# A conditional transformer stack on 8 cores: loads, projections and attention of block 0 re-ordered

### What does this kernel compute?

```python
def rmsnorm(x, w):
    return x * jax.lax.rsqrt(jnp.mean(x * x, axis=-1, keepdims=True) + EPS) * w
def film(x, cond, w, b):
    ss = cond @ w + b                      # w: 256 x 512
    scale, shift = jnp.split(ss, 2, axis=-1)
    return x * (1.0 + scale[:, None, :]) + shift[:, None, :]
h = film(rmsnorm(x, norm1_w), cond, film1_w, film1_b)
Q = h @ q_w + q_b
K = h @ k_w + k_b
V = h @ v_w + v_b
scores = jnp.einsum('bnd,bmd->bnm', Q, K) * D ** (-0.5)
attn = jax.nn.softmax(scores, axis=-1)
out = jnp.einsum('bnm,bmd->bnd', attn, V)
x = x_in + (out @ proj_w + proj_b)
h = film(rmsnorm(x, norm2_w), cond, film2_w, film2_b)
h = jax.nn.gelu(h @ mlp_w1 + mlp_b1, approximate=False) @ mlp_w2 + mlp_b2
return x_in + h
```

### What does the change do?

- `x` is loaded ahead of `ada_first`. `ada_first` and `w_qkv` are loaded in parts: the first 512 conditioning columns, then (behind the small loads) the key columns, the other 512 conditioning columns, the query columns, the value columns. Three issues are added.
- The conditioning of the first norm and that of the second are two passes of products, copies and turns; the copies move from VectorE to ScalarE.
- ScalarE multiplies the query weights by D ** -0.5 before it rounds them. Each key and query part then has one ScalarE pass (high part, with the bias); VectorE forms the low part from PSUM in two instructions, `(ps + bias) - hi`, where it had one on the biased PSUM.
- The projection of the second chunk's values goes from before the scores to behind the first two score tiles; transposes, scores and values of the attention are re-ordered, and the transposes of the second norm go ahead of the last output projection.
- The constant products at the start are 23, 3 in place of 16, 8, and those between the transposes (3 twice) go.

```diff
@@ -67,7 +67,8 @@
 ADA_AT = [0, 8, 20, 32]
 NADA = sum(ADA_TILES)
 
-ADA_FIRST = [(0, 0), (0, 512)]
+ADA_FIRST, ADA_SECOND = [(0, 0)], [(0, 512)]
+HALF_ADA = 512
 ADA_REST = [(1 if c < 6 else 2, P * ADA_TILES[0] + 512 * c) for c in range(7)]
 HEAD_SCALE = HD ** -0.5
@@ -100,7 +101,7 @@
 STEPS = U + LEAD + LAGV
 EXTRA_AT = tuple(LEAD + n for n in (1, 5, 9, 13, 21, 29))
 NORM_AT = 3
-WARM = (16, 8, 3, 3, 1, 0, 8, 5)
+WARM = (23, 3, 5, 3, 1, 0, 8, 5)
 WARM_NORM = {1: 7, 2: 3, LAST: 3}
 WARM_PEAKS = {1: 1, 2: 9}
 WARM_SHIFT = 5
@@ -233,6 +234,7 @@
         h_lo = sb("h_lo", [P, 2, DT, NC], F32R)
         v32_at = top[0]
         v32 = sb("v32", [P, CT, D])
+        film_rows = sb_at(v32_at, "film_rows", [P, 1, N])
         low32 = sb_at(v32_at, "low32", [P, 2, NC])
         rows = sb("rows", [P, NROW, D])
         gates_at = top[0]
...
@@ -306,6 +308,12 @@
         def group(l, gg):
             return (l - 1) * 2 * G + gg + 1
 
+        def part_bias(l, at, t):
+
+            if l == 0 and at == 2:
+                return vec[:, VEC_AT["kb0"] + t:VEC_AT["kb0"] + t + 1]
+            return qk_par[:, l // 2, at + 1, t:t + 1]
+
         def hidden_no(l, c, f):
             return FT * (seq(l, c) - 1) + f + 1
@@ -404,12 +412,15 @@
         @block.sync
         def _(sp):
             sp.dma_start(cond_col[:], cond_in).then_inc(S["ld_cond"], 16)
-            sp.dma_start(ada_first[:], ada_w[:, :, 0:P * ADA_TILES[0]]).then_inc(S["ld_ada0"], 16)
             sp.dma_start(x[:], x_in).then_inc(S["ld_x"], 16)
+            sp.dma_start(ada_first[:, :, 0:HALF_ADA], ada_w[:, :, 0:HALF_ADA]).then_inc(S["ld_ada0"], 16)
             sp.dma_start(ident[:], identity).then_inc(S["ld_first"], 16)
             sp.dma_start(ada_bias[:], ada_b).then_inc(S["ld_first"], 16)
             sp.dma_start(vec[:], vecs).then_inc(S["ld_first"], 16)
-            sp.dma_start(w_qkv[:], wqkv[0]).then_inc(S["ld_wqkv"], 16)
+            sp.dma_start(w_qkv[:, :, D:2 * D], wqkv[0][:, :, D:2 * D]).then_inc(S["ld_wk"], 16)
+            sp.dma_start(ada_first[:, :, HALF_ADA:], ada_w[:, :, HALF_ADA:P * ADA_TILES[0]]).then_inc(S["ld_ada1"], 16)
+            sp.dma_start(w_qkv[:, :, 0:D], wqkv[0][:, :, 0:D]).then_inc(S["ld_wq"], 16)
+            sp.dma_start(w_qkv[:, :, 2 * D:], wqkv[0][:, :, 2 * D:]).then_inc(S["ld_wqkv"], 16)
             sp.dma_start(w_1[:], w1[0]).then_inc(S["ld_w1"], 16)
             sp.dma_start(rows[:], rows_in.broadcast_to([P, NROW, D])).then_inc(S["ld_rows"], 16)
             sp.dma_start(w_o[:, 0:DT, :], wo0).then_inc(S["ld_wo"], 16)
...
@@ -700,13 +711,13 @@
                                   weights[:, t, col - at:col - at + N], start=(t == 0), stop=(t == DT - 1))
                 last.then_inc(S["ada_summed"], 1)
 
-            def turn_conditioning(parts, banks, done):
+            def turn_conditioning(parts, banks, done, kept=ada_rows):
 
                 pe.wait_ge(S["ada_kept"], done)
                 for c in range(0, len(parts), GH):
                     m = Q4 * min(GH, len(parts) - c)
                     for k in range(NT):
-                        last = turn(ps[:, banks[c // GH], P * k:P * k + m], ada_rows[0:m, c // GH, P * k:P * (k + 1)], ident[0:m, 0:m])
+                        last = turn(ps[:, banks[c // GH], P * k:P * k + m], kept[0:m, c // GH, P * k:P * (k + 1)], ident[0:m, 0:m])
                 last.then_inc(S["ada_turned"], 1)
 
             def gate(bank, part, half):
@@ -803,23 +814,24 @@
                 last.then_inc(S["o0_summed"], 1)
 
             def attention0():
-                pe.wait_ge(S["q_split"], seq(0, 1))
                 pe.wait_ge(S["k_split"], seq(0, 1))
                 scores0(0)
+                pe.wait_ge(S["ada_biased"], 2)
                 scores0(1)
+                project_v(0, 1)
+                pe.wait_ge(S["q_split"], seq(0, 1))
+                turn0(0)
+                turn0(1)
+                scores0(2)
                 pe.wait_ge(S["v_stored"], seq(0, 1))
-                turn0(0)
-                scores0(2)
-                turn0(1)
+                values0(0)
                 scores0(3)
-                values0(0)
                 turn0(2)
+                proj(0, 0)
                 turn0(3)
-                proj(0, 0)
                 values0(1)
-
+                turn_normed(0, 1, 0)
                 proj(0, 1)
-                turn_normed(0, 1, 0)
                 pe.wait_ge(S["cond_formed"], 2)
                 pe.wait_ge(S["ld_ada"], 16)
...
@@ -1127,16 +1139,19 @@
             pe.wait_ge(S["cond_formed"], 1)
             pe.wait_ge(S["ld_ada0"], 16)
             conditioning(ADA_FIRST, ada_first, 0, (TS[0],))
+            pe.wait_ge(S["ld_first"], 16 * 3)
+            turn_normed(0, 0, 0)
             keep_warm(OB, WARM[1])
-            pe.wait_ge(S["ld_first"], 16 * 3)
             turn_conditioning(ADA_FIRST, (TS[1],), 1)
-            for c in range(2):
-                turn_normed(0, 0, c)
-                keep_warm(OB, WARM[2])
-            for c in range(2):
-                project_k(0, c)
-                project_q(0, c)
-                project_v(0, c)
+            turn_normed(0, 0, 1)
+            pe.wait_ge(S["ld_ada1"], 16)
+            conditioning(ADA_SECOND, ada_first, 0, (PK[0],))
+            project_k(0, 0)
+            turn_conditioning(ADA_SECOND, (PK[1],), 2, film_rows)
+            project_q(0, 0)
+            project_v(0, 0)
+            project_k(0, 1)
+            project_q(0, 1)
             attention0()
             mlp(0, 0)
             mlp(0, 1)
@@ -1181,8 +1196,8 @@
             def affine(l, dst, at, bank):
 
                 for t in range(DT):
-                    last = A(dst[:, t, :], ps[:, bank, NC * t:NC * (t + 1)], ACT.Identity, scale=qk_par[:, l // 2, at, t:t + 1],
-                             bias=qk_par[:, l // 2, at + 1, t:t + 1])
+                    scale = 1.0 if l == 0 else qk_par[:, l // 2, at, t:t + 1]
+                    last = A(dst[:, t, :], ps[:, bank, NC * t:NC * (t + 1)], ACT.Identity, scale=scale, bias=part_bias(l, at, t))
                 return last
 
             def round_part(l, c, at, bank, which, scale):
...
@@ -1204,7 +1217,7 @@
 
             def bias_part(l, at, bank, which):
 
-                if l in (0, 2):
+                if l == 2:
                     affine(l, ps[:, bank, :].rearrange("p (t n) -> p t n", t=DT), at, bank).then_inc(S[which + "_biased"], 1)
 
             def round_k(l, c):
@@ -1335,22 +1348,39 @@
             A(cond[:, 0, :, 0:1], cond_col[:].unsqueeze(2), ACT.Identity).then_inc(S["cond_formed"], 1)
             A(cond[:, 1, :, 0:1], cond_col[:].unsqueeze(2), ACT.Silu)
             A(cond[:, 2, :, 0:1], cond_col[:].unsqueeze(2), ACT.Gelu_apprx_tanh).then_inc(S["cond_formed"], 1)
+            act.wait_ge(S["ld_first"], 16 * 3)
+            A(qk_par[:, 0, 1, :], vec[:, VEC_AT["qb0"]:VEC_AT["qb0"] + DT], ACT.Identity, scale=D ** -0.5).then_inc(S["qb_scaled"], 1)
+            act.wait_ge(S["ada_summed"], 1)
+            A(ada_rows[0:Q4, 0, :], ps[0:Q4, TS[0], :], ACT.Identity).then_inc(S["ada_kept"], 1)
+
+            def round_weights(k):
+                A(wqkv_hi[:, :, D * k:D * (k + 1)], w_qkv[:, :, D * k:D * (k + 1)], ACT.Identity).then_inc(S["wqkv_rounded"], 1)
+
+            act.wait_ge(S["ld_wk"], 16)
+            round_weights(1)
+            round_normed(0, 0, 0)
+            act.wait_ge(S["ld_wq"], 16)
+
+            A(w_qkv[:, :, 0:D], w_qkv[:, :, 0:D], ACT.Identity, scale=D ** -0.5).then_inc(S["wq_scaled"], 1)
+            act.wait_ge(S["wq_scaled"], 1)
+            round_weights(0)
+            act.wait_ge(S["ada_summed"], 2)
+            A(film_rows[0:Q4, 0, :], ps[0:Q4, PK[0], :], ACT.Identity).then_inc(S["ada_kept"], 1)
             act.wait_ge(S["ld_wqkv"], 16)
-            for k in (1, 0, 2):
-                A(wqkv_hi[:, :, D * k:D * (k + 1)], w_qkv[:, :, D * k:D * (k + 1)], ACT.Identity).then_inc(S["wqkv_rounded"], 1)
-            for c in range(2):
-                round_normed(0, 0, c)
-            for c in range(2):
-                round_k(0, c)
-                round_q(0, c)
-                bias_q(0, c)
+            round_weights(2)
+            round_normed(0, 0, 1)
+            act.wait_ge(S["qb_scaled"], 1)
+            round_k(0, 0)
+            round_q(0, 0)
+            round_k(0, 1)
+            round_q(0, 1)
             exp0(0)
             exp0(1)
             copy0(0)
+            copy0(1)
             exp0(2)
-            copy0(1)
+            out0(0)
             exp0(3)
-            out0(0)
             copy0(2)
             copy0(3)
             out0(1)
@@ -1417,18 +1447,17 @@
             A1, B1, A2, B2 = range(4)
 
             def first_params():
-                s0 = D ** -0.5
                 bias_ada(ADA_FIRST, (TS[1],), 0, 1)
 
-                STT(out=par[:, 0, A1, :], in0=mod(0, 0), scalar=1.0, in1=v("n1w0"), op0=ALU.add, op1=ALU.mult)
-                V.tensor_copy(par[:, 0, B1, :], mod(0, 1))
```

(61 more changed lines are left out.)

### What does the profiler show before the change?

One profiled execution on the slowest core, in us unless ns is written; L12 is line 12 of the kernel. 1 busy time (PEld: TensorE's weight loads), 2 busy tenths in 40 slices (PEclk: granted clock), 3 DMA queues, 4 the chain that ended last, 5 costly groups with the idle time before them and its releaser, 6 DMA issues. The chain is left out here.

```text
span 385.9 us, 7410 instructions; the slowest of 8 cores (381.5 to 385.9 us)
## 1 busy us (share of the span) xinstructions
PE 353.7 (92%) x2766; PEld 287.9 (75%) x2766; DVE 261.0 (68%) x615; ACT 214.5 (56%) x448; POOL 161.8 (42%) x250
## 2 busy tenths in 40 slices
PE   6797999898999999998998899999999998899986
PEld 6595868797876766597997777766699986555776
DVE  0664268856989875468577998875377539999542
ACT  4175243442575667664471676668745328889162
POOL 2299464500069104825120268007552246995020
PEclk9899999999999999999998999999999998999999
DMA  6999219954443100000076352000000296000000
GB/s 152 319 325 303 90 14 213 215 109 122 135 158 144 56 3 0 2 0 3 3 170 130 86 212 84 2 3 2 2 7 0 52 249 214 3 2 0 2 3 27
DMA packets 14376, 34.88 MB, mean 90 GB/s; under 512 B 1802, under 2 KB 10731, under 8 KB 12284
## 3 DMA queue, kind: packets, MB, share of 16 engines
q1 hardware_dynamic: 13716, 33.82, 31.9%
q10 hardware_dynamic: 624, 0.59, 0.7%
HBM read 26.60 MB, written 0.28 MB: 70 GB/s over the span
## 5 line engine op out<-in xcount | busy, mean ns | idle before, releaser
L1260 ACT ACTIVATE probsT<-ps 128x512 f32<-128x512 f32 x128 | 73.7, 600 | 36.6 <-PE ps L897 33.0
L536 POOL TENSOR_TENSOR rstd<-veps,neg_half 128x2 f32<-128x2 f32 x15 | 10.5, 703 | 134.2 <-DVE veps L1485 115.3
L897 PE MATMUL ps<-q_ring,k_ring 128*128 128x256 f32 x256 | 55.0, 298 | 2.1 <-ACT probsT L1260 1.8
L897 PEld LDWEIGHTS ps<-q_ring,k_ring 128*128 128x128 f32 x256 | 41.9, 189 | 13.1 <-ACT probsT L1260 7.3
L1616 DVE TENSOR_REDUCE neg_max<-ps 128x1 f32<-128x512 f32 x64 | 41.5, 683 | 9.9 <-PE ps L847 9.4
L566 POOL TENSOR_TENSOR w_lo<-w,w_hi 128x256 fp32r<-128x256 f32 x64 | 46.8, 765 | 0.0
L1606 DVE TENSOR_REDUCE neg_part<-ps 128x2 f32<-128x512 f32 x64 | 40.0, 682 | 6.5 <-PE ps L839 6.5
L1320 ACT ACTIVATE hid_hi<-ps,vec 128x256 fp32r<-128x256 f32 x56 | 26.6, 474 | 29.6 <-PE ps L1074 29.2
L1746 DVE TENSOR_TENSOR hid_lo<-ps,hid_hi 128x256 fp32r<-128x256 f32 x56 | 23.1, 420 | 21.4 <-ACT ps L1321 21.4
L693 PE MATMUL ps<-ones 128*128 128x128 f32 x230 | 34.3, 300 | 1.3 <-DVE msq L1791 1.3
L910 PE MATMUL ps<-probsT,v_aug 128*32 128x256 f32 x512 | 34.3, 385 | 0.0
(11 more groups left out here) (165 smaller groups left out, 835.2 us busy)
## 6 DMA issues: line engine op xcount, KB each, us to landing
w<-in_w SPq DMA_DIRECT2D x8, 1024.0 KB, 7.3
ada_rest<-in_ada_w SPq DMA_DIRECT2D x1, 3584.0 KB, 30.5
q_ring<-stage SPq DMA_DIRECT2D x14, 256.0 KB, 4.5
w_qkv<-in_wqkv SPq DMA_DIRECT2D x4, 768.0 KB, 8.4
k_ring<-stage SPq DMA_DIRECT2D x11, 256.0 KB, 4.0
q_ring<-zeros_ones SPq DMA_DIRECT2D x5, 512.0 KB, 10.1
k_ring<-zeros_ones SPq DMA_DIRECT2D x5, 512.0 KB, 19.9
rows<-in_rows SPq DMA_DIRECT2D x1, 1152.0 KB, 16.8
```

Source lines behind the costliest of these rows:

```text
L897: last = mm(ps[:, TS[u % 2], NC * j:NC * (j + 1)], k_ring[:, k_head(l, i), P * kt:P * (kt + 1)], q_ring[:, c, i, :], start=True, stop=True)
L1260: A(probsT[:, prob_tile(u), :], ps[:, TS[u % 2], :], ACT.Exp).then_inc(S["exp_done"], 1)
```

### What were the times without the change?

| | |
|---|---|
| time before, median of 3 (lowest, highest) | 389.22 us (386.89, 416.21) |
| the profiled execution, its own time | 387.71 us |
| its span on the slowest core | 385.9 us |
| spans of the 8 cores | 381.5 to 385.9 us |
| PE busy | 353.7 us, 92% of the span |
| DVE busy | 261.0 us, 68% |
| ACT busy | 214.5 us, 56% |
| POOL busy | 161.8 us, 42% |
| `ada_rest` load, issue to landing | 30.5 us |

### What was expected?

The prediction took TensorE's wait for loads at block 0's start as the bound; scores start 5.8 us earlier, less part of the values' 1.56 us moved into the attention, net 4.7 us: 384.5 us, faster by 1.2%, range 380.5 to 389.5.

### What happened to the run time?

The kernel now needs 0.54% less time.

In the first series the changed kernel took 384.70 us (median of 20 runs, 382.41 to 387.20) beside 387.24 us for the kernel before (20 runs). The ratio is 0.9946, 95% interval 0.9922 to 0.9970: faster by 0.5%, 2.1 us. A second series of the same kernel (10 runs) beside 17 fresh runs of the kernel before gave 0.9963 (0.9934 to 0.9991).

What follows compares the result with a forecast made beforehand.

Steps and rivals of the forecast that it cites:

- The key columns release the start: Start of block 0: key columns land near 13.5 us, second conditioning half near 14.5, so first keys start at about 16.
- The times forecast for block 0: Block 0 start: first keys about 16 us, first query product 18.9, four projections (6.2 us at most), scores near 24.8.
- Without the second ScalarE pass the scores follow the projections closely: Before block 0's scores: dropping that pass, 4.0 us over eight instructions, lets scores follow the projections closely, 5.8 us earlier.
- The second chunk's values, moved behind the first scores, lengthen the attention by 1.56 us less 0.5 us of waits: Block 0 attention: takes in the 1.56 us projection, about 0.5 us of waits absorbs part; net gain 4.7 us.
- After block 0 everything should shift as it is: Behind block 0: everything should shift unchanged, keeping the net 4.7 us gained there.
- The way to the other side: Block 0 start: split loads land late, hold TensorE, its clock drops; loss of 2 us, 391 us; over 2% slower 0.07.
- The rsqrt behind GpSimd's split: Block 0, second norm: GpSimd splits MLP weights until 42.1 us; the rsqrt, due near 42, would just miss it.

### Why was the prediction right or wrong?

**What the time did.** 384.5 us was predicted, 384.70 measured. That match is partly luck: it was counted as 4.7 us off a base of 389.22, the middle one of three runs (386.89, 389.22 and 416.21 us); over 20 runs the kernel before takes 387.24, and the gain is 2.1 us by the ratio (0.9946), about 3 us by the mean span of the cores (383.5 to 383.65 before, 380.5 to 380.7 after).

**Main cause.** x loaded ahead of the conditioning weights. It is in at about 6 us instead of 10.8, and statistics, scaling, transposes and modulation move with it, so that the first key product starts at 14.7 us instead of 18.7 (mean of eight cores). With x behind both halves of the conditioning weights again, and everything else of the change kept, keys started at 19.7 us, MLP 0 at 53.0 (before 53.5, changed 49.4) and the kernel took 387.24 us, ratio 0.9977, not told apart from the kernel before. With only the new start, projections and attention as before, 3.0 of the 4.1 us at MLP 0 and 2.4 of the 3.2 us of the mean span stayed. The late x costs in two ways, by its own lateness and by the low clock that follows TensorE's wait for it on seven of the eight cores. On the eighth, which kept the full clock, MLP 0 started at 51.2 us, 1.9 us behind the changed kernel, where the mean of all was 3.6 us behind; by this one core about half of that loss is the clock's. The two conditioning passes, their copies on ScalarE and the new counts of constant products were kept in every run, so their share is not known.

**"The key columns release the start": wrong.** The prediction took the landing of the key columns, near 13.5 us, to be what the first key product waits for. It had read the slowest core, where the query, key and value weights were rounded from 17.39 us, 2.2 us before the first key product. On the other cores they were in at 13.2 to 16.7 us, on six of the eight by 14.5. Core 3 of the kernel before, same timeline columns:

```profile
10.15 0.75 DVE L1471 BATCH_NORM_STATS2 stats<-x 128x6 f32<-128x256 f32 x2 [8.93 <-DMA x<-in_x]
...
13.23 1.68 ACT L1340 ACTIVATE wqkv_hi<-w_qkv 128x512 fp32r<-128x512 f32 x3 [6.19 <-DMA w_qkv<-in_wqkv]
...
13.94 4.82 POOL L626 TENSOR_TENSOR wqkv_lo<-w_qkv,wqkv_hi 128x256 fp32r<-128x256 f32 x6 [0.21 <-ACT wqkv_hi L1340]
...
14.54 0.66 PE L722 MATMUL ps<-ident,z 128*128 128x128 f32 x4
...
16.66 0.99 DVE L1505 TENSOR_SCALAR hf<-ps,par 128x256 f32<-128x256 f32 x2
...
17.24 0.87 ACT L1179 ACTIVATE h_hi<-hf 128x256 fp32r<-128x256 f32 x2 [2.33 <-DVE hf L1505]
```

Its weights are in at 13.23 and GpSimd has the low part of the keys done by 15.8, yet TensorE transposes x at 14.54, VectorE makes `hf` at 16.66, ScalarE rounds it at 17.24, and the keys follow at 17.9. What hangs on x was the last to come. In the changed kernel the key columns landed at 10.1 us on the slowest core and their low part was done by 13.1; the first key product at 14.41 came directly behind the second conditioning pass and the rounding of x's rows. With query, key and value columns in one transfer but x in front, the keys started at 16.3 us, and the scores at 24.6 and MLP 0 at 49.4, nothing lost; the kernel took 384.02 us.

**The times forecast for block 0: keys near 16, first query product at 18.9, scores at 24.8.** Measured on the slowest core 14.41, 17.36 and 25.13, mean scores 24.6. Two misses cancel: the start was 1.6 us earlier, and from the first query product to the scores it took 7.8 us where 5.9 were forecast. The forecast's own sum was short there: four projections of 1.56 us behind 18.9 end at 25.1, not 24.8.

**"Without the second ScalarE pass the scores follow the projections closely": wrong.** With that pass put back alone MLP 0 started 0.2 to 0.7 us later, so it was worth little. From first keys to scores the changed kernel took 9.9 us for five projections, where it was 10.8 for six, and TensorE stood idle 1.6 us of it (mean of eight cores), hardly less than the 1.7 us before: 0.26 us for the second conditioning rows, 0.58 us for the low part of the query weights, the rest in front of the scores. The query columns had landed by 13.3 us on all cores; they waited for ScalarE, which scales and rounds them behind the rows of x. In front of the scores it was `rows`, a load with the bias of the values: on seven of eight cores VectorE stood 0.9 to 2.75 us before it could store the first values, ahead of the second key part in its order, and on three of them TensorE waited longer for it, 0.76 to 1.48 us in place of 0.43. The prediction did not look at what the faster start would run into.

**The second chunk's values, moved behind the first scores, lengthen the attention by 1.56 us less 0.5 us of waits: right in size.** From scores to MLP 0 the changed kernel took 24.8 and 25.0 us instead of 24.0, 0.8 and 1.0 us more. But the projection's old place would have been almost as good: with it back ahead of the scores MLP 0 came 0.3 to 0.7 us later, of which 0.2 to 0.3 us were there at the first keys.

**"After block 0 everything should shift as it is": wrong, by 0.5 to 1 us.** The MLP of block 0 starts 3.7 to 4.1 us earlier, the cores end 2.8 to 3.2 us earlier (over all runs). Most of the loss lies between the MLPs of blocks 1 and 2, where the code is the same: 0.4 and 0.7 us more in the two traced executions. At the change from block 1 to block 2 TensorE computes first products for the softmax's row maxima and waits for transfers to the key ring. Core 4 of the changed kernel, a row of its timeline and two windows:

```profile
201.37 0.98 PE L851 MATMUL ps<-k_ring,q_ring 125*128 125x256 f32 x6 [1.33 <-DMA k_ring<-stage]
```

```profile
198.00:202.00 4.00, 2.36 (x18) 1.95 (x17) 2.57 (x5) 0.00 (x0) 0.00 (x0) 1.00 1.08 236
202.00:206.00 4.00, 3.69 (x19) 3.49 (x19) 3.93 (x8) 0.37 (x1) 0.00 (x0) 0.57 0.04 9
```

Two things go with the loss. The wait for the key ring is 0.8 us before and 1.2 and 1.1 us in the two executions after (mean of eight cores). And the clock: after this wait it is at 0.57 in 202 to 206 us. Such a stretch of low clock near there is in the records of 3 of 8 cores before, and of 6 and 8 in the two executions of the changed kernel. What it costs depends on when it comes. Over the 64 cores of the eight traced executions (both kernels and the experiments), the stage from those first products to the MLP takes 70.65 us without a low stretch (19 cores), 70.8 us where the stretch starts 3 to 6 us behind them (33 cores), and 72.4 us where it starts 8 to 10 us behind (12 cores); all 45 with one take 71.2 us. The late kind is on one core before, and on one and four after. The kernel before had low stretches at 14 to 20 us too, on 5 cores, where TensorE was mostly waiting or at constant products, so the mean clock over the whole span is the same (0.993 to 0.994). Why the wait is longer and the clock falls there more often is not settled; with the second ScalarE pass of block 0 back the wait was 0.8 us again, in both kernels that had it, but no run moved that stage by itself.

**The way to the other side.** The prediction feared that the split loads would land late and hold TensorE, at a loss of 2 us. They did not: in the traced execution the second conditioning half was in by 12.5 us and the query columns by 13.3 on every core, before their use. `rows` landed as early as before, but was now wanted 3 us sooner; that wait gave one traced execution its slowest core and cost less than the start gained. The rsqrt behind GpSimd's split, which the prediction thought would just miss it, was no collision: the split ended at 38.1 us, not 42.1, as it too had started earlier, and the rsqrt came at 41.45.

### What carries over to other kernels?

Load first what has the longest chain of small steps in front of TensorE (here x: statistics, rsqrt, scaling, transpose, modulation, rounding), not what is largest. Before pricing a wait at the start, read it on all cores: the slowest one showed weights at 17.4 us as the limit where most had them by 14.5 and waited for x. When a start is moved forward, list the loads that the next consumers take in program order; a bias behind a megabyte of weights can become the next wait. Fewer, larger loads can do as well as finely ordered ones: with the query, key and value columns in one transfer the keys started 1.6 us later and nothing was lost at the scores.

### What did the runs show of the hardware?

The arrival of the same early load differs between cores of one execution by up to 4 us (qkv weights of the kernel before: 13.2 to 17.4 us). Three transfers of 1 KB rows in place of one of 3 KB rows went with a rate of 300 and 307 (two executions) instead of 331 GB/s in 9.5 to 20 us, mean of eight cores; the cause is not isolated. A TensorE wait of 1.9 us was followed by a granted clock of 0.66 over 26 to 31 us (core 2 in the second traced execution of the changed kernel); a wait of 2.2 us at the same place on core 4 was followed by 1.00, and so was one of 2.81 us on one core with x loaded late again. Around 200 us the changed kernel's cores do the same work and still differ: core 4, with a wait of 1.33 us and 2.36 us of work in 198 to 202 us, fell to 0.57 in the next 4 us; core 7, with a wait of 0.88 us and 2.81 us of work, stayed at 1.00. Where the clock was low, the second conditioning pass took 3.18 us instead of 1.90 (core 1 with x loaded late again, and the changed kernel).
